# Odd chunks of the first inverse finished by ScalarE and GpSimd, and the set-up of a recurrence moved

**Profile.** The page is one execution under the profiler, slowest core; times in us unless marked ns, Lnnn a source line. Parts: engine busy times, 40 slices in busy tenths (PEclk is TensorE's granted clock), DMA queues, the critical chain, the costliest instruction groups (busy, mean ns, idle before and its releaser), DMA issues. The chain is left out here.

```text
span 1122.8 us, 23671 instructions; the slowest of 8 cores (1116.7 to 1122.8 us)
## 1 busy us (share of the span) xinstructions
PE 1059.0 (94%) x9798; PEld 528.2 (47%) x9798; DVE 824.1 (73%) x1527; ACT 735.0 (65%) x835; POOL 374.4 (33%) x520
## 2 busy tenths in 40 slices
PE   4699999999999999979899899999999998899998
PEld 3333233222222224756566355555555554566665
DVE  5889999999999998965699745555555556544443
ACT  4499999999999997541443144555455542367776
POOL 6244455465766650000000044444444444000000
PEclk9999999999999999999999999999999998799999
DMA  8998888778887862015000020000000000013334
GB/s 240 242 233 209 215 216 222 175 182 189 187 194 177 195 156 75 1 45 184 8 2 2 10 79 1 1 1 1 1 1 1 1 2 1 2 54 127 123 137 165
DMA packets 48795, 113.91 MB, mean 101 GB/s; under 512 B 13952, under 2 KB 14464, under 8 KB 47408
## 3 DMA queue, kind: packets, MB, share of 16 engines
q1 hardware_dynamic: 35568, 78.24, 24.6%
q0 software_dynamic: 13120, 34.16, 13.0%
HBM read 28.47 MB, written 16.78 MB: 40 GB/s over the span
## 5 line engine op out<-in xcount | busy, mean ns | idle before, releaser
L677 ACT ACTIVATE arena<-arena,spline_knots 128x2048 f32<-128x2048 f32 x192 | 366.8, 1993 | 11.5 <-DVE arena L604 11.3
L710 PE MATMUL ps<-arena,w_taps 128*32 128x512 f32 x3072 | 357.5, 600 | 9.7 <-ACT arena L677 7.6
L534 POOL DMA_DIRECT2D arena<-images x256 | 214.4, 845 | 180.1 <-DVE arena L604 148.2
L604 DVE TENSOR_SCALAR arena<-arena,spline_knots 128x2048 f32<-128x2048 f32 x192 | 255.9, 1337 | 21.8 <-PE ps L710 12.0
L1489 POOL TENSOR_TENSOR images<-images,arena 64x256 f32<-64x256 f32 (+1 forms) x192 | 133.6, 696 | 277.8 <-ACT arena L1462 267.7
L710 PEld LDWEIGHTS ps<-arena,w_taps 128*32 128x32 f32 x3072 | 88.7, 109 | 258.1 <-issue 177.2
L1550 PE MATMUL ps<-arena,w_taps 128*128 128x130 f32 (+1 forms) x1024 | 182.4, 301 | 2.3
L1430 DVE SCALAR_TENSOR_TENSOR arena<-ps,small,arena 128x128 f32<-128x128 f32 (+1 forms) x256 | 90.2, 352 | 128.0 <-PE ps L1550 127.4
L1550 PEld LDWEIGHTS ps<-arena,w_taps 128*128 128x128 f32 x1024 | 133.4, 190 | 99.4 <-DVE arena L1430 99.4
L1462 ACT ACTIVATE arena<-ps,small 128x520 f32<-128x520 f32 x64 | 44.5, 695 | 153.4 <-DVE arena L1430 149.9
L1206 PE MATMUL ps<-images,wc_scaled 64*64 64x512 f32 x512 | 132.2, 619 | 3.9 <-DVE images L1282 2.0
(11 more groups left out here) (194 smaller groups left out, 1029.0 us busy)
## 6 DMA issues: line engine op xcount, KB each, us to landing
arena<-images SPq DMA_DIRECT2D x256, 128.0 KB, 4.6
arena<-images POOLq DMA_DIRECT2D x256, 128.0 KB, 4.7
images<-in_x SPq DMA_DIRECT2D x64, 256.0 KB, 6.4
out<-arena SPq DMA_DIRECT2D x64, 256.0 KB, 2.0
arena<-in_r_pack SPq DMA_DIRECT2D x8, 1024.0 KB, 6.8
arena<-in_k_pack SPq DMA_DIRECT2D x2, 1024.0 KB, 6.7
w_taps<-in_w SPq DMA_DIRECT2D x40, 4.0 KB, 1.7
w_forward<-in_c_dw POOLq DMA_DIRECT2D x1, 128.0 KB, 2.9
```

The source lines that it names most:

```text
L534: eng.dma_start(PAIR[k % 2][lane * C:(lane + 1) * C, q * 2 * SC:(q + 1) * 2 * SC], X[q * C:(q + 1) * C, k * 2 * SC:(k + 1) * 2 * SC])\
L604: eng.tensor_scalar(SQ[n % 4].rearrange("p (q n) -> p q n", q=Q), u, ktab[:, at + d:at + d + 1], ktab[:, at + 3 + d:at + 4 + d], ALU.max, ...
L677: eng.activation(SQ[n % 4], SQ[n % 4], ACT.Square, bias=ktab[:, at + 6 + d:at + 7 + d]).then_inc(squared, 1)
L710: last = eng.matmul(PS[q * C:(q + 1) * C, i % 3 * 2 + part, :], diag[:, at:at + C], SQ[n % 4][:, q * SC:(q + 1) * SC], start=(d == 0), sto ...
```

**Starting point.**

- time, median of 3: 1124.74 us (1124.53 to 1125.42)
- profiled execution: 1124.61 us, span 1122.8 us on the slowest core
- busy in the span: PE 1059.0 (94%), DVE 824.1 (73%), ACT 735.0 (65%), POOL 374.4 (33%)
- inverse 1: first and last finish (L1282): start at 546.5 and 629.3 us
- norm 2: last fillers of TensorE (L512): from 636.27, 4.54 us for 10 records, end of norm at 641.1 us
- scan, end: last bn_stats, last fold: 947.78 us; 947.91 us, 1.94 us
- Gelu of the last inverse (L1260), 128x512 from PSUM: 692 ns mean
- a scaling of a 128x128 tile on VectorE (L437): 0.29 us

**Task.**

```python
x = x + _L0_conv_ref(_gn(x), grid, W)          # spline per channel
x = x + _L1_conv_ref(_gn(x), R_real, R_imag, W, b)
x = x + _L2_conv_ref(_gn(x), w, b)             # recurrence over the 256 rows
x = x + _L3_conv_ref(_gn(x), kernel, conv_w, conv_b)

# layer 1, last lines: v_out is an inverse transform from a 32x32 spectrum
w = x @ W.T + b
return relu(v_out + w)

# layer 2: one step per row
r = relu(conv_row(row + carry) + b)            # r is carry and output
```

**Modification.** In inverse 1 even chunks are finished as before. For odd chunks the mixing weights have no identity (a second pair of scaled weights, made in norm 1), ScalarE writes relu(PSUM + bias) into one of four buffers, and GpSimd adds that to x. Statistics are taken three chunks behind the finish instead of one. In norm 2 GpSimd sets part of the recurrence's tiles, and five fillers become two. At the end of the scan all remaining turns come before the remaining statistics.

```diff
@@ norm_vector, layer 1
                     eng.scalar_tensor_tensor(wcs[:, 0:P], wc[:, :], nscale[:, 0:1], ident[:, :], ALU.mult, ALU.add)
+                    eng.tensor_scalar(dw[:, 0:P], wc[:, :], nscale[:, 0:1], None, ALU.mult)
+                    eng.tensor_scalar(dw[:, P:2 * P], wc[:, :], nscale[:, 1:2], None, ALU.mult)
@@ norm
+                @block.gpsimd
+                def _(eng):
+                    scan_tiles(eng)
...
                     norm_tensor(eng, layer, sums, 1)
-                    busy(5)
+                    busy(2)
@@ inverse
-            psum_read = added if layer == 1 else gelu_done
+            rectified, pool_added = S("rectified"), S("added_by_pool")
+            def plain(n):
+                return layer == 1 and n % 2 == 1
+            def psum_read(n):
+                if layer == 3:
+                    return gelu_done, n + 1
+                return (rectified if plain(n) else added), n // 2 + 1
@@ inverse, GpSimd
+                        for n in range(1, CHUNKS, 2):
+                            eng.wait_ge(rectified, n // 2 + 1)
+                            act = ACTT[n // 2 % 4].rearrange("p (h j) -> p h j", j=2)
+                            eng.tensor_tensor(columns(n), columns(n), act, ALU.add).then_inc(pool_added, 1)
@@ inverse, TensorE
-                            eng.wait_ge(psum_read, n - NBANK + 1)
+                            eng.wait_ge(*psum_read(n - NBANK))
...
+                        weights = dw if plain(n) else wcs
@@ inverse, ScalarE
                     for n in range(CHUNKS):
+                        if plain(n):
+                            eng.wait_ge(summed, n + 1)
+                            if n >= 8:
+                                eng.wait_ge(pool_added, n // 2 - 3)
+                            eng.activation(ACTT[n // 2 % 4], PS[:, n % NBANK, :], ACT.Relu,
+                                           bias=cbias[:, n // CPI:n // CPI + 1]).then_inc(rectified, 1)
...
                         w = next_wave_out(n, (5, 7) if layer == 1 else (3, 6))
                         if w:
                             for k in range(2 if layer == 1 else 1):
                                 wave_out(eng, copy, k, w)
@@ inverse, VectorE
-                            finish(n)
-                            if n:
-                                measure(n - 1)
+                            if not plain(n):
+                                finish(n)
+                            if n >= LAG:
+                                measure(n - LAG)
...
-                        measure(CHUNKS - 1)
+                        for n in range(CHUNKS - LAG, CHUNKS):
+                            measure(n)
@@ scan_setup: its second half becomes a function for GpSimd
+        def scan_tiles(eng):
+            ch = Chain(eng, S("scan_tiles"))
             cols = pad_cols[:, :].rearrange("p (b j) -> p b j", b=B)
             ch.link(eng.memset(pad_rows[:, :], 0.0))
...
+                    ch.link(eng.tensor_copy(Z_ODD[k][half, :, :, at],
+                                            bias[2][half, :].unsqueeze(2).broadcast_to([P // 2, 4, B])))
@@ scan, VectorE, end
                     for n in range(done, NCK * 4):
                         turn(n)
+                    for n in range(done, NCK * 4):
                         measure(n)
```

More of the change, by code:

```diff
@@ L1202, in add_x @@
                         if n >= NBANK:
-                            eng.wait_ge(psum_read, n - NBANK + 1)
+                            eng.wait_ge(*psum_read(n - NBANK))
                         at = n // CPI * P
+                        weights = dw if plain(n) else wcs
                         for k in range(2):
-                            last = eng.matmul(bank(n)[OF_X[k]], wcs[OF_X[k], at + k * HALF:at + (k + 1) * HALF],
+                            last = eng.matmul(bank(n)[OF_X[k]], weights[OF_X[k], at + k * HALF:at + (k + 1) * HALF],
                                               columns(n)[OF_X[k]], start=True, stop=False)
@@ L1285, in measure @@
                     def measure(n):
-                        eng.wait_ge(added, n + 1)
+                        eng.wait_ge(pool_added if plain(n) else added, n // 2 + 1)
                         eng.bn_stats(stats[:, n * 6:n * 6 + 6], columns(n))
@@ L1339, in scan_setup @@
             yield
+        def scan_tiles(eng):
+            ch = Chain(eng, S("scan_tiles"))
+            cols = pad_cols[:, :].rearrange("p (b j) -> p b j", b=B)
             ch.link(eng.memset(pad_rows[:, :], 0.0))
-            yield
+            ch.link(eng.memset(V_EVEN, 0.0))
             ch.link(eng.memset(pad_cols[:, :], 0.0))
-            yield
             ch.link(eng.memset(pad_rows[0:32, LOWER], 1.0))
-            yield
             ch.link(eng.memset(pad_rows[32:64, UPPER], 1.0))
-            yield
-            cols = pad_cols[:, :].rearrange("p (b j) -> p b j", b=B)
             ch.link(eng.memset(cols[0:32, :, J:JS], PAD))
-            yield
             ch.link(eng.memset(cols[32:64, :, 0:1], PAD))
-            yield
-            ch.link(eng.memset(V_EVEN, 0.0))
             for k in range(2):
                 for half, at in ((LOWER, J), (UPPER, 0)):
-                    last = eng.tensor_copy(Z_ODD[k][half, :, :, at],
-                                           bias[2][half, :].unsqueeze(2).broadcast_to([P // 2, 4, B]))
-            ch.link(last)
+                    ch.link(eng.tensor_copy(Z_ODD[k][half, :, :, at],
+                                            bias[2][half, :].unsqueeze(2).broadcast_to([P // 2, 4, B])))
         def scan():
```

**Estimate beforehand.** In inverse 1, TensorE was expected to stall for ScalarE's copies queued behind Relus. The stage's +17 us, the clock's +13 and -3 given back summed to +27 us: 1151 us, range 1134 to 1163.

**After the run.** The edit cost 2.4% of the run time.

The changed kernel takes 1152.56 us (median of 4 runs) beside 1125.08 us for the kernel before; the ratio is 1.0244, interval 1.0176 to 1.0311, so it is 27.5 us slower (20 to 35 by the interval).

A forecast was written before the change was run, and what follows sets the result against it.

The forecast's parts named there:

- a wait of TensorE: Inverse 1: TensorE stalls 4.6 us per eight chunks for ScalarE's copies; the stage ends about 17 us later.
- the clock behind it: Inverse 1: stalls halve TensorE's granted clock for 4 to 6 us each, 2 to 3 us more per stall, 13 in all.
- 3 us given back: Norms and scan's end: fewer fillers and last turns first, against two extra scalings, enter the sum as -3 us.
- TensorE's own work for eight chunks: Inverse 1: 0.87 us per chunk and 1.21 us per half of a pair of waves, 9.4 us for eight chunks.
- VectorE's relief: Inverse 1: every second finish off VectorE leaves it 0.98 us per chunk; alone, the stage shrinks some 15 us.
- the case in which the copies do not gate: Inverse 1, strongest opposite case: waves come out early enough, VectorE's or TensorE's pace holds, 1108 us; chance of faster 0.10.
- The small parts: Fillers 2.6 us and last turns 0.8 us gained, two first-norm scalings 0.6 us lost; -3 us in the sum.

**Why the prediction was right, and where its sum was not.**

The forecast was 27 us slower, in the sum 17 us for a wait of TensorE, 13 us for the clock behind it, 3 us given back. Measured are 27.5 us (1152.6 against 1125.1). The main cause is the one named: ScalarE's copies of the waves, now queued behind its Relus, make TensorE wait 3.9 us in every eight chunks. That the total came out within 1 us is in part luck, as terms of the sum were off in both directions.

**Main cause: an engine's own order turned a free copy into a gate.** In the kernel before, ScalarE had little to do in this stage and copied each pair of waves out while TensorE worked on. The change puts Relus, which wait for the sums of odd chunks, ahead of these copies in ScalarE's order, and TensorE may not make new waves until the copies are out. It stood still for 3.9 us in every eight chunks, where the making of waves waited for no copy before. Moving only the copies to earlier places, with every other part of the change kept, gave 1118.1 us instead of 1152.6. Adding only the wait for the sums ahead of the copies to the kernel before, without Relus or GpSimd, gave 1149.2 instead of 1124.5. The Trainium skill, page "Perfetto Trace Analysis", section "Tensor Engine Instruction (MATMUL, LD_WEIGHTS)", says that ScalarE, VectorE and GpSimd are strictly first in, first out; here, with the wait alone added, ScalarE indeed idled for 4.0 us in front of copies whose data lay ready.

**The wait: right, by two errors that cancelled.** The forecast had 6.4 us from the sum of chunk 5 of every eight to the last copy, a wait of 4.6 us, and 14 us for eight chunks at full clock. Measured are 5.5 us, 3.9 us and, with the waits filled by matmuls of no use so that the clock stays up, 14.07 us. The copies took 1.05 us, not the 1.24 us read from the kernel before. And TensorE's own work for eight chunks was taken as 9.4 us (0.87 us per chunk and 1.21 us per call that makes waves), but is 10.1 us in the kernel before and 10.3 us with the waits filled (14.07 less the 0.25 us of waiting and the four fillers of 0.87 us). A wait too long and work too short made the right sum, by luck. What the pitch of 0.44 us between two rounds left out is the changeover between chunk matmuls and waves: from the start of one wave call to the next, two chunks apart, were 3.31 us, where the durations (1.21 and twice 0.87) give 2.95.

**The clock: the mechanism right, its size too large.** The forecast took two to three us per wait, 13 us in all, from a fall of the clock at the end of the recurrence, and a low clock for 4 to 6 us each time. It was low for 3.4 to 10.3 us at a time, 24 to 38 us per core. With the waits filled by matmuls of no use it stayed at 1.00 and the kernel took 1142.6 us: the clock cost 10 us. The remaining loss of the stage, 106.2 less 87.5 or 18.7 us, is the wait less what the change gains; 17 were forecast.

**What VectorE's relief is worth: mis-sized.** The prediction said that by the relief alone the stage would shrink by some 15 us, and gave 1108 us for the case in which the copies do not gate. With the copies moved to earlier places, which is that case, the kernel took 1118.1 us. The stage went from 87.5 to 83.8 us, 3.7 us less. While waves are made, the first 48 chunks, TensorE needs 10.2 to 10.3 us for eight chunks (10.4 less a wait of 0.2 us with the copies early), and the kernel before took 10.1 us for them: VectorE (a finish and statistics every 1.3 us) and TensorE were about equally full, and half a finish less could gain only in the last sixteen chunks. On one core followed through both kernels (core 4) the first 48 chunks took 1.3 us more and the last sixteen 4.7 us less, 15.5 instead of 20.2. Two things went wrong in this term. TensorE's work, read as 9.4 us, is 10.1 or more, so that the first 48 chunks had nothing to gain. And 15 us did not follow from the forecast's own numbers: eight chunks at 9.4 instead of 10.4 us are 6 us over six groups, and sixteen chunks at 0.87 to 0.98 instead of 1.3 us are 5 to 7, together 11 to 13.

**The small parts: right in sum.** Forecast were 2.6 us for the fillers and 0.8 us for the last turns, less 0.6 us for two more scalings in the first norm. With the recurrence's tiles on GpSimd, three fillers fewer and the last turns first, and the inverse as before, the kernel took 1122.2 us, 2.3 us less than before; the norm was 2.5 us shorter on the median core and the scan's end 0.7. The fillers alone went from 4.54 us to 1.96, which is that gain; what the tiles on GpSimd are worth, no run separates. In the changed kernel the norm was only 1.7 us shorter, as on half of the cores it took 10.3 us instead of 8.8, with the clock low for the last two fillers. The two scalings took 0.28 us each and put the next instruction off by 0.4 us; at the start of the inverse, which differs by 6 us or more between the cores of either kernel, this can't be seen.

In all, the stage took 87.5 us before. With the copies early it took 83.8 us, which is 3.7 less for the relief; with the copies late and the waits filled 106.2, which is 22.4 more for the wait; with the waits unfilled 116.3, which is 10.1 more for the clock. These are differences between runs and add up by construction.

**What to carry to other kernels.**

Before work that waits for one producer is given to an idle engine, look at what that engine already does for others, and who waits for it: the new wait goes ahead of everything behind it in the engine's order. Put copies that feed TensorE where their data becomes ready, and only then the work that follows TensorE; here the copies' places in ScalarE's order, steps 2 and 4 of eight instead of 5 and 7, are worth 34 us. And read the capacity of the next engine over a whole period, start to the same start again, with its changeovers; adding the pitches of its parts gave 9.4 us for what took 10.1 in the kernel before.

**What the runs showed of the hardware.**

ScalarE's copy of 64x512 float32 from PSUM took 1228 ns at the median in the kernel before and 1233 ns in the changed kernel with the copies early, 1130 ns with only the wait added to the kernel before, but 1050 ns in the changed kernel and 1038 ns with fillers in its waits:

```profile
L1243 ACT ACTIVATE arena<-ps x24: 1043/1228/1467, 549.5 to 604.0; 64x512 f32<-64x512 f32 x24
```

```profile
L1268 ACT ACTIVATE arena<-ps x24: 1017/1038/1127, 554.4 to 628.5; 64x512 f32<-64x512 f32 x24
```

The first is the kernel before, the second the one with filled waits; the three numbers are minimum, median and maximum in ns. TensorE being busy is not the reason by itself, as it is busy through the fillers too. Chunk matmuls beside the copy are not the reason by themselves either. With only the wait added, the last copy of each four took 1.20 to 1.24 us on core 4 with no matmul running, only finishes and statistics on VectorE. In the changed kernel the copy at 563.70 us took 1.05 us beside chunk matmuls, a finish on VectorE and an addition on GpSimd. In the waits of the changed kernel, a copy with such an addition beside it took 1.12 us and the next, mostly without one, 1.02. The cause of the slow copies stays open.

A wait of TensorE of 3.0 us, with only the wait for the sums added to the kernel before, was enough to bring the clock down (1.00 in the microseconds from 569 to 571, 0.69 in the one in which TensorE begins again, 0.50 in the next); with waits of 0.2 us, in the changed kernel with the copies early, it stayed at 1.00. How long it then stays low differs from wait to wait within one kernel: 3.4 to 10.3 us here.
